# Products with the values ahead of the scores in TensorE's rounds

**Profiler page.** How to read it: one execution, slowest core, us unless ns; L and a number is a source line. 1 busy time by engine, 2 the same in 40 slices (tenths; PEclk the granted TensorE clock), 3 DMA queues, 4 the chain that set the end, 5 groups by cost and what they waited for, 6 DMA issues and landing times.

```text
span 673.4 us, 16718 instructions
## 1 busy us (share of the span) xinstructions
PE 621.2 (92%) x4860; PEld 522.8 (78%) x4860; DVE 473.8 (70%) x2258; ACT 498.4 (74%) x1601; POOL 298.2 (44%) x340
## 2 busy tenths in 40 slices
PE   1878999999999999999999999997697999999996
PEld 1657888787887888878878887885475999999995
DVE  5466577668657766765775775557866888888884
ACT  3277867867877786786777778675507999999994
POOL 1133433334244244333424334332505878787874
PEclk9999999999999999999999999996999999999999
DMA  7113101001001000100100000023000000000000
GB/s 195 35 60 118 65 18 36 1 5 42 6 5 31 17 0 20 33 0 5 36 12 5 27 21 0 21 64 137 1 1 31 28 28 23 31 23 31 25 33 31
DMA packets 23600, 21.86 MB, mean 32 GB/s; under 512 B 4928, under 2 KB 22800, under 8 KB 23568
## 3 DMA queue, kind: packets, MB, share of 16 engines
q1 hardware_dynamic: 21664, 18.85, 9.3%
q10 hardware_dynamic: 1904, 2.62, 1.4%
HBM read 10.23 MB, written 4.19 MB: 21 GB/s over the span
## 4 chain that ended last, share of the span: by engine, by line
PE 65%; ACT 15%; DVE 11%; issue 8%; DMA 1%; DVEq 1%; ACTq 0%
ACT probs L604 11%; PE ps_job L1000 9%; PE ps_job L1001 8%; PE ps_job L1002 8%; PE ps_score L1019 6%; PE ps_y L1049 5%; PE ps_pt L1030 5%; PE ps_o L1133 5%; PE ps_o L1134 4%; PE ps_z L1133 4%; PE ps_z L1134 4%; PE ps_th L1146 4%; DVE xn L840 2%; ACT y_hi L626 2%; PE ps_job L1064 1%
## 5 line engine op out<-in xcount | busy, mean ns | idle before, releaser
L604 ACT ACTIVATE probs<-probs,neg_max 120x128 f32<-120x128 f32 (+3 forms) x544 | 206.9, 382 | 116.5 <-DVE neg_max L800 116.4
L518 POOL TENSOR_TENSOR probs<-probs,row_rec 120x512 f32<-120x512 f32 (+1 forms) x144 | 133.8, 949 | 286.0 <-DVE row_rec L811 286.0
L604 ACT ACTIVATION_READ_ACCUMULATOR probs<-probs,neg_max 120x1 f32 (+2 forms) x544 | 102.2, 188 | 0.0
L800 DVE CUSTOM_DVE_ANT_0 probs<-ps_score,mask_block 120x128 f32<-120x128 f32 (+1 forms) x416 | 92.5, 281 | 13.5 <-issue 12.9
L542 POOL TENSOR_TENSOR hg<-hid,gain 128x1024 f32<-128x1024 f32 x32 | 77.1, 2409 | 36.6 <-ACT hid L666 36.6
L1049 PE MATMUL ps_y<-pt,v_all 128*64 128x240 f32 (+3 forms) x576 | 72.1, 371 | 11.6 <-ACT pt L616 8.7
L1019 PE MATMUL ps_score<-kb,q 64*120 64x128 f32 (+3 forms) x1088 | 78.5, 283 | 1.3 <-DVE neg_max L800 1.0
L1000 PE MATMUL ps_job<-wo_hi,y_hi 128*128 128x256 f32 x256 | 77.9, 304 | 0.0
L1019 PEld LDWEIGHTS ps_score<-kb,q 64*120 64x120 f32 (+2 forms) x1088 | 65.1, 182 | 16.2 <-issue 8.7
L1030 PE MATMUL ps_pt<-ident,probs 120*128 120x120 f32 (+3 forms) x544 | 69.7, 270 | 3.5 <-POOL probs L518 3.5
L1002 PE MATMUL ps_job<-wo_hi,y_lo 128*128 128x256 f32 x256 | 71.9, 281 | 0.0
(11 more groups left out here) (138 smaller groups left out, 1470.4 us busy)
## 6 DMA issues: line engine op xcount, KB each, us to landing
x_all<-in_L_attn_X_dram SPq DMA_DIRECT2D x8, 512.0 KB, 3.6
out_dram<-f_out SPq DMA_DIRECT2D x32, 128.0 KB, 1.7
w_raw<-in_L_ffn_w_dram SPq DMA_DIRECT2D x2, 1024.0 KB, 7.1
v_all<-v_st SPq DMA_DIRECT2D x16, 112.0 KB
st_wq<-in_L_attn_Wq_dram ACTq DMA_DIRECT2D x1, 1024.0 KB, 8.2
st_wo<-in_L_attn_Wo_dram ACTq DMA_DIRECT2D x4, 256.0 KB, 10.5
v_all<-v_st SPq DMA_DIRECT2D x16, 64.0 KB
v_all<-v_all SPq DMA_DIRECT2D x56, 4.0 KB
```

What stands on the lines that cost most here:

```text
L518: pool.tensor_tensor(p, p, row_rec[0:un.rows, un.slot, 0:2 * un.groups].unsqueeze(2) .to_broadcast([un.rows, 2 * un.groups, un.keys]), ALU ...
L604: last = act.activation(p, p, ACT.Exp, scale=-1.0, bias=neg_max[0:un.rows, un.slot, 2 * r + g:2 * r + g + 1], accum_out=row_sum[0:un.rows, ...
L800: last = dve.tensor_tensor_reduce(probs[0:un.rows, u // 2 % 3, un.slot, group, 0:un.keys], ps_score[g][0:un.rows, col:col + un.keys], mask ...
```

**Old kernel.**

| what | before |
|---|---|
| time, median of 3 runs (lowest to highest) | 675.34 us (675.04 to 676.67) |
| profiled execution | 675.26 us, span 673.4 us |
| granted TensorE clock, mean | 0.992 |
| TensorE busy | 621.2 us (92%) |
| ScalarE busy | 498.4 us (74%) |
| VectorE busy | 473.8 us (70%) |
| GpSimd busy | 298.2 us (44%) |
| chain that ended last | TensorE 65%, ScalarE 15%, VectorE 11%, issue 8% |

**Reference program.**

```python
# attention: 16 heads, 4 key/value heads, head size 64, window W = 64, sink S = 4
x = layernorm(X)
Q = (x @ Wq).reshape(b, t, 16, 64)
K = (x @ Wk).reshape(b, t, 4, 64)      # each used by 4 query heads
V = (x @ Wv).reshape(b, t, 4, 64)
M = (j <= i) & ((j < S) | (j >= max(i - W + 1, 0)))
logits = where(M, einsum('bthd,bshd->bhts', Q / 8, K), -max_float)
P = exp(logits - max(logits)) * M;  P = P / sum(P)
x = X + einsum('bhts,bshd->bthd', P, V).reshape(b, t, 1024) @ Wo
# feed-forward: two layer norms, ternary weights w1 (1024 x 256) and w2 (256 x 1024)
h = gelu(layernorm(layernorm(x), g1, b1) @ ternary(w1).T + b1)
x = x + layernorm(h, g2, b2) @ ternary(w2).T + b2
```

**Modification.** In every round the call for the products with the values now stands ahead of the two calls for the scores. Both functions are as they were, waits included: `outputs_of` waits for `pt_done` and `y_free` (and in some rounds for values that a DMA moves), `scores_of` for `score_free` and in some rounds for queries and keys.

```diff
             def body(phase, b):
                 for d in range(ROUNDS):
+                    if has(phase, 0 if d >= 2 else -1):
+                        outputs_of(phase, b, d - 2)
                     if has(phase, 0):
                         scores_of(phase, b, 2 * d)
                         scores_of(phase, b, 2 * d + 1)
-                    if has(phase, 0 if d >= 2 else -1):
-                        outputs_of(phase, b, d - 2)
                     if phase == DRAIN and d == 5:
                         pe.wait_ge(y_free, 1 + ALL_UNITS // 2)
                         step(0, -1)
```

**Effect.** Run time went up by 8.8%.

The kernel after takes 734.88 us (median of 4 runs, 733.79 to 735.67), the kernel before 676.00 us in the same comparison (675.04 to 676.78). The ratio is 1.0876, with a 95% interval of 1.0861 to 1.0890: 8.8% slower. The forecast was 733 us.

A forecast was written before the change was run, and what follows sets the result against it. TensorE, busy 92% of the span, was taken to bound the attention rounds; the swap closes a loop through `pt`, adding 72 x 0.8 = 58 us, feed-forward unchanged. Forecast 733 us, 8 times in 10 between 710 and 750.

The forecast's parts named there:

- The loop `pt`, products, scores, VectorE, ScalarE, `pt`: Attention rounds: path from scores to `pt`, plus hand-over and products, forecast at 7.00 and 8.05 us in two rounds.
- a path from the scores to `pt`: Attention rounds, kernel before: scores through VectorE and ScalarE's exponentials to the `pt` copy; 5.73 us in the first round.
- a light one: Round starting at 253.80 us in the kernel before: loop of 7.00 against 6.37 us, so 0.63 longer.
- a heavy one: Round starting at 272.47 us in the kernel before: loop of 8.05 against 5.98 us, so 2.07 longer.
- a hand-over of 0.24 us: From the end of `pt` on ScalarE to the start of TensorE's products, 279.25 to 279.49 us.
- a part of the latter hidden: Heavy round: part of the 2.07 us extra hidden, since VectorE gets 1 us more for emptying banks.
- VectorE came late to the scores: Attention rounds, kernel before: VectorE starts late on some scores, still emptying banks; the swap gives it 1 us more.
- 0.8 us a round: Estimated loss remaining per attention round, over 8 batches of 9 rounds: 72 x 0.8 = 58 us.
- The way to the other side: Later scores only use ScalarE's 116.5 us idle ahead of exponentials, `pt` in time: 672 us; faster by over 0.3%: 3%.

**Why the prediction was right.**

**The main cause.** The swap makes TensorE wait for `pt`, ScalarE's copy of the transposed probabilities, before it makes the next scores, and `pt` itself comes at the end of ScalarE's work on the last scores. The loop `pt`, products, scores, VectorE, ScalarE, `pt` is longer than TensorE's own work in most rounds, and TensorE idles for the rest. The numbers that show it: its matmuls sat idle 70.2 us ahead of the products with the values in place of 11.6, while the span grew by 60.1 us. And with ScalarE's part of the loop cut by 0.83 us in a full round (one exponential made in place of the second four) and no order changed, the time went from 734.88 to 690.13 us in the kernel after, and only from 675.85 to 668.62 us in the kernel before.

**The mechanism** was the prediction's. It said that in the kernel before a path from the scores to `pt`, almost as long as the round, runs beside TensorE's work and is covered by the scores, and that the swap closes it to a loop. In the kernel after seven of the nine rounds of a middle batch show a wait for `pt`. With the wait for `pt` put ahead of the scores and the products left behind them, the kernel took 695.07 us; with the products there too, 734.88. So the wait gives a third of the loss and the products in the loop two thirds.

The Trainium skill, "PSUM — Partial Sum Buffer", section "Engine vs sequencer instructions", says that the queues of ScalarE, VectorE and GpSimd are strictly first in, first out, and that TensorE's matmuls start and complete in program order, while a weight load can overlap matmuls in flight. This trace agrees on the matmuls: where the products waited 1.60 us for `pt`, none of the 16 score products behind them started before them, though VectorE had read out the scores of the round before some 3.6 us earlier.

**The sum for single rounds.** The prediction worked out two rounds of the kernel before, a light one (6.37 us, with the narrower scores at the start of a batch) and a heavy one (5.98 us). It added to the path from scores to `pt` a hand-over of 0.24 us and the products, 1.03 us, and got loops of 7.00 and 8.05 us, with a part of the latter hidden. Measured were 6.76 and 7.44 us. The products took only 0.96 us of the loop, as the scores began that long after them. In the light round the rest is the hand-over: 0.05 us, from 290.86 + 0.77 = 291.63 to 291.68. In the heavy round 0.53 us were hidden ahead of the first exponential: from the start of the scores it came 2.27 us later before (272.47 to 274.74), 1.74 us later after (307.25 to 308.99). These are the rows of VectorE and of ScalarE in the kernel before:

```profile
272.84 1.44 DVE L840 TENSOR_SCALAR xn<-x_all,moments,rstd 128x256 f32 x2
...
274.74 0.40 ACT L604 ACTIVATE probs<-probs,neg_max 120x128 f32<-120x128 f32 x1 [0.89 <-DVE neg_max L800]
```

The prediction said that VectorE came late to the scores because it was still emptying banks. The row shows another reason: it was still normalizing the next batch's rows (`xn`), until 274.28. The effect was the one forecast, the work that caused it was not.

**The size over all rounds.** 0.8 us a round, 58 us in all, was an estimate chosen between the two rounds worked out, and no row fixes it. It was 6.80 us a batch, 0.76 a round, in the six middle batches, and more at the edges: 10.7 us in the first and 8.2 us in the last batch, 9.5 us each in the mean, 1.05 a round. That 72 equal rounds give nearly the right sum (58 against 59.7 us) is owed in part to these two errors cancelling, and that is luck. At the edges the wait reached 3.56 us.

**The way to the other side**, that later scores would only use up ScalarE's idle time, did not happen: that idle time grew from 116.5 to 177.5 us. It was not slack. ScalarE had nothing to do while it waited for the scores, but the exponentials and the copy behind them in its order were on the loop.

**Where the later expectations missed.** With half of a round's scores put back ahead of the products the kernel took 714.77 us, not 697: the idle time ahead of the products fell by 32.0 us, but TensorE's own busy time grew by 10.5 us, since the scores were made in two groups. Copying `pt` between the halves of the exponentials was thought to be free in the old order, and the kernel took 721.55 us, 46.2 more: 22.8 us are new idle time, ahead of the transposes and for the late `xn`, less what the wait for `pt` gave back, and 22.1 us are longer busy time of TensorE, whose granted clock fell from 0.992 to 0.962.

**What stays open.** How the extra of the two edge batches divides was not tried. TensorE's busy time grew there by 3.3 and 2.3 us at a lower granted clock, out of 10.7 and 8.2; the rest is idle time, and whether missing cover by other jobs or ScalarE's setup work makes it is not shown.

**What to carry to other kernels.**

Before two blocks of an engine's queue are swapped, ask what each of them waits for, and whether the thing waited for depends on the other block one round earlier: if so, the swap closes a loop through the other engines, and the new round is the sum of the loop, however little work moves. The block that starts the longest path to the next wait goes first, and the block that waits stands behind it and is covered by it. Idle time on the engine in the middle told nothing about slack here: ScalarE's 116.5 us hid none of the loss. The distance between the end of its last output and the use of it did.

**What was not expected of the hardware.**

TensorE's granted clock fell in places where the new waits are long. In the kernel after, after 3.55 us idle, 16 score products took 2.07 us instead of 1.14, and the same again near 518 us, after 2.99 us idle (timeline of TensorE):

```profile
51.27 1.19 PE L1049 MATMUL ps_y<-pt,v_all 128*64 128x240 f32 x8 [3.55 <-ACT pt L616]
52.39 2.07 PE L1019 MATMUL ps_score<-kb,q 64*120 64x128 f32 x16
...
517.01 1.44 PE L1049 MATMUL ps_y<-pt,v_all 92*64 92x96 f32 x8 [2.99 <-ACT pt L620]
518.38 2.07 PE L1019 MATMUL ps_score<-kb,q 64*120 64x128 f32 x16
```

The stretches (window us, then busy us of TensorE's matmuls, weight loads, VectorE, ScalarE, GpSimd; granted clock; DMA share; GB/s) of the kernel after:

```profile
48.00:60.00 12.00, 6.23 (x40) 4.72 (x42) 6.59 (x31) 7.72 (x29) 3.30 (x5) 0.86 0.29 88
505.00:545.00 40.00, 29.10 (x221) 23.46 (x219) 27.91 (x160) 21.19 (x86) 16.23 (x14) 0.79 0.20 70
284.92:348.09 63.17, 55.80 (x465) 45.92 (x465) 38.96 (x237) 42.27 (x167) 21.11 (x30) 1.00 0.05 14
```

The clock stands between its levels of 1.2 and 2.4 GHz there only as a mean of both; in the middle batches, with waits up to 1.62 us, it stayed full. So the clock is no part of their 6.80 us each, and the mean over the kernel moved only from 0.992 to 0.981. With `pt` copied between the halves of the exponentials it did count: after 2.63 us idle the mean was 0.57 over 8 us, and the mean over the whole kernel was 0.962.

The idle time just before does not settle it. After 2.50 us idle at 59.83 the products ran at the full clock (1.03 us). And in the last batch of the kernel before, 16 score products took 2.06 us behind a gap of only 0.55, in a stretch with several gaps:

```profile
463.73 2.06 PE L1019 MATMUL ps_score<-kb,q 64*120 64x128 f32 x16 [0.55 <-DVE neg_max L800]
```

The Trainium skill, "TensorE: Matmul & The Clock Gate", section "What's actually happening", says that half rate is the default and activity releases it. The rows agree as far as they go: the matmuls were busy for 6.23 of 12.00 us and for 29.10 of 40.00 us in the two low stretches, and for 55.80 of 63.17 us in the middle batch at full clock.
